# Weighted expert rows scattered to their tokens' places as tiles finish, with a plain-load end, and smaller GpSimd pieces in the attention

### What is the reference?

```python
x1 = attention_block(x)            # sliding-window softmax attention + linear attention, mixed
x2 = x1 + mlp(ln(x1)) + moe0(...)  # top-2 of 8 experts, hidden width 256
x3 = x2 + mixer(ln(x2))            # RWKV-like token mixer
# last: top-2 of 8 experts on the normalised rows, hidden width 512
out[token] = x3[token] + sum(w[token, k] * (gelu(h[token] @ w1[e_k]) @ w2[e_k]) for k in (0, 1))
```

### What does the change do?

In the second expert layer a row that is scattered takes two numbers with it, the place that its result has in a new buffer `yt_d` (slot, token) and its weight, so rows of `xs_d1` are 130 numbers wide. For that the normalised rows are written once for each of the two slots, and the ring that holds them is three blocks of 1024 tokens deep, not four. A finished tile is multiplied by the weights of its rows and scattered to `yt_d` by one indirect DMA of GpSimd; rows of padding go to places of their own. ScalarE and VectorE do the copies of the weights that GpSimd did. The end loads two slots of a group with one plain DMA, adds them to `X` and stores the group. The table of row numbers of the second layer falls away. In the attention, five GpSimd operations are cut into 2 or 4 pieces each, with their semaphore counts (`x0`, `low`, `lin_min`, `lin_res`). Some set-up semaphores are merged.

```diff
+        def send_rows(pool):
+            with pool.Fori(0, NT // XR) as k:
+                for s in range(XR):
+                    i = XR * k + s
+                    pool.wait_ge(S.my, NT + i + 1 + START)
+                    pool.wait_ge(S.gath[s % 4], sent_before(i, s))
+                    nc.gpsimd.indirect_dma_start(out=yt_d[:, :], out_offset=bass.IndirectOffsetOnAxis(ap=sent[:, s:s + 1], axis=0),
+                                                 in_=YB[s // 2][:, s % 2, :], in_offset=None).then_inc(S.gath[s % 4], 16)
...
+            def up_weights(i, s):                       # ScalarE
+                e = act.value_load(TB[1]["tab"][0:1, 1, bass.ds(i, 1)], min_val=0, max_val=EX - 1)
+                act.wait_ge(S.mup, first + i - 3 + START)
+                V.activation(WBU[s % 4], w_up[1][:, bass.ds(e, 1), :].rearrange("p a f -> p (a f)"), ACT.Copy).then_inc(S.wu1, 1)
...
             def result(i, s, k):                        # VectorE
...
-                    V.tensor_copy(y, psO[s % 2][:, 0, :]).then_inc(S.my, 1)
+                    dve.wait_ge(S.gath[s % 4], sent_before(XR * k, 0) + 16 * (s // 4) - 16)
+                    V.scalar_tensor_tensor(out=sent[:, s:s + 1], in0=TB[1]["i128"][:, bass.ds(i, 1)], scalar=pcol[:, 0:1], in1=XB[1][:, s, D:D + 1],
+                                           op0=ALU.add, op1=ALU.max)
+                    V.tensor_scalar(y, psO[s % 2][:, 0, :], XB[1][:, s, D + 1:D + 2], None, ALU.mult).then_inc(S.my, 1)
+            def down_weights(i, s):
+                    e = dve.value_load(TB[1]["tab"][0:1, 1, bass.ds(i, 1)], min_val=0, max_val=EX - 1)
+                    dve.wait_ge(S.mdn, first + i - 3 + START)
+                    V.tensor_copy(WBD[s], w_dn[1][:, bass.ds(e, 1), :].rearrange("p a f -> p (a f)")).then_inc(S.wd1, 1)
...
         def moe_load(sp, layer, i, s):
-            sp.wait_ge(S.xtp, NT * layer + i - XR + 1 + START)
+            if layer == 0:
+                sp.wait_ge(S.xtp, i - XR + 1 + START)
+            else:
+                sp.wait_ge(S.gath[s % 4], sent_before(i - XR, s) + 16)
...
         def tail_sp(sp):
+            for s in range(4):
+                sp.wait_ge(S.gath[s], 128 * NG // 4 + 16 * (NT // 4))
             for n in range(NG):
-                sp.dma_start(out_d[n], X[:, n * GT:(n + 1) * GT, :]).then_inc(S.out, 16)
+                sp.wait_ge(S.comb, 8 * NG + 2 * (n - 7) + START)
+                sp.dma_start(YT[n % 8].rearrange("p k j f -> p k (j f)"),
+                             yt_d[(NT + 1) * P:, :].rearrange("(k g p j) f -> g p k (j f)", k=2, p=P, j=GT)[n]).then_inc(S.xs[n % 8], 16)
-        def tail_pool(pool):
-            for n in range(NG):
-                gather(pool, 1, n, GL[n % 4], n % 4, 8 * (NG + n - 3) + START)
+        def tail_act(act):
+            for n in range(NG):
+                act.wait_ge(S.comb, 8 * NG + 2 * n + 2 + START)
+                act.dma_start(out_d[n], X[:, n * GT:(n + 1) * GT, :]).then_inc(S.out, 16)
         def tail_dve(dve):
             for n in range(NG):
-                combine(dve, 1, n, GL[n % 4], n % 4, NG // 4 + n // 4 + 1)
+                for k in range(2):
+                    V.tensor_tensor(xg, YT[n % 8][:, k], xg, ALU.add).then_inc(S.comb, 1)
...
         def mixer_apply(dve, n):
-                V.tensor_scalar(YN[b % 4][q][:, j, :], X[:, 2 * GT * b + i, :], mv2[b % 2][:, i, 0:1], rstd8[b % 2][:, i:i + 1],
-                                ALU.subtract, ALU.mult).then_inc(S.lna, 1)
+                V.tensor_scalar(y[:, j, :, 0:D], X[:, 2 * GT * b + i, :].unsqueeze(1).to_broadcast([P, 2, D]), mv2[b % 2][:, i, 0:1],
+                                rstd8[b % 2][:, i:i + 1], ALU.subtract, ALU.mult).then_inc(S.lna, 1)
+            V.tensor_copy(y[:, :, :, D], tid[:, :, n * GT:(n + 1) * GT].rearrange("p k j -> p j k")).then_inc(S.lna, 1)
+        def mixer_weights(dve, b):
+            dve.wait_ge(S.rt1, 29 * b + 29 + START)
+            for q in range(2):
+                V.tensor_copy(YN[2 * (b % 3) + q][:, :, :, D + 1], wk[1][:, n * GT:(n + 1) * GT, :])
...
-                V.tensor_tensor(X1[n % 2], XN[n % 4], bcb[:, :].unsqueeze(1).to_broadcast([P, GT, D]), ALU.add).then_inc(S.x0, 1)
+                for j in range(GT):
+                    V.tensor_tensor(X1[n % 2][:, j, :], XN[n % 4][:, j, :], bcb[:, :], ALU.add).then_inc(S.x0, 1)
...
+            def lowest():
+                for i in range(2):
+                    for h in range(2):
+                        c = slice(h * 2 * P, (h + 1) * 2 * P)
+                        V.tensor_tensor(parts[:, i, 2, c], res[:, i, c], parts[:, i, 1, c], ALU.subtract).then_inc(S.low, 1)
```

More of the change, by code:

```diff
@@ L46, in build @@
     hT_d = nc.dram_tensor("hT_d", [NG, P, GC], F32, kind="Internal").ap()
-    xs_d = [nc.dram_tensor(f"xs_d{i}", [EX * REG, D], F32, kind="Internal").ap() for i in range(2)]
-    ys_d = [nc.dram_tensor(f"ys_d{i}", [NT * P, D], F32, kind="Internal").ap() for i in range(2)]
+    ROW = D + 2
+    xs_d = [nc.dram_tensor(f"xs_d{i}", [EX * REG, (D, ROW)[i]], F32, kind="Internal").ap() for i in range(2)]
+    ys_d = nc.dram_tensor("ys_d", [NT * P, D], F32, kind="Internal").ap()
+    yt_d = nc.dram_tensor("yt_d", [(NT + 1) * P + 2 * B * L, D], F32, kind="Internal").ap()
     xr_d = nc.dram_tensor("xr_d", [NG, P, GT, D], F32, kind="Internal").ap()
@@ L61, in build @@
         wk = [sb(f"wk{i}", [P, TILES, 2]) for i in range(2)]
-        dt = [sb(f"dt{i}", [P, 2, TILES]) for i in range(2)]
+        dt0 = sb("dt0", [P, 2, TILES])
         didx = [[sb(f"didx{i}{j}", [P, 2, (1 + i) * GT], U32) for j in range(2)] for i in range(2)]
@@ L117, in build @@
         QS, KS = ([halves[2 * i + k].bitcast(BF16).rearrange("p (h t) -> p h t", h=H) for i in range(3)] for k in range(2))
-        VA = [sb(f"VA{i}", [P, GT, H, E + 1]) for i in range(3)]
-        VL = [sb(f"VL{i}", [P, GT, H, E + 1]) for i in range(3)]
+        VW = GT * H * (E + 1)
+        vals = sb("vals", [P, 6 * VW])
+        VA, VL = ([vals[:, (3 * k + i) * VW:(3 * k + i + 1) * VW].rearrange("p (j h e) -> p j h e", j=GT, h=H) for i in range(3)]
+                  for k in range(2))
         SB = [sb(f"SB{i}", [P, H, 32]) for i in range(2)]
@@ L196, in build @@
         xT = [carve(L + 4) for _ in range(2)]
-        YN = [[big[3][:, (2 * i + q) * GC:(2 * i + q + 1) * GC].rearrange("p (j f) -> p j f", j=GT) for q in range(2)] for i in range(4)]
+        HALF = GT * 2 * ROW
+        YN = [(vals, big[3])[i // 3][:, i % 3 * HALF:(i % 3 + 1) * HALF].rearrange("p (j k f) -> p j k f", j=GT, k=2) for i in range(6)]
         SG = carve(2, GC)
@@ L208, in build @@
         GB = [big[2][:, i * 2 * GC:(i + 1) * 2 * GC].rearrange("p (k j f) -> p k j f", k=2, j=GT) for i in range(4)]
-        GL = [big[3][:, i * 2 * GC:(i + 1) * 2 * GC].rearrange("p (k j f) -> p k j f", k=2, j=GT) for i in range(4)]
-        XB = xT[1][:, 0:L].rearrange("p (a t) -> p a t", t=P)
+        XB = [xT[1][:, 0:L].rearrange("p (a t) -> p a t", t=P), arena[:, 0:XR * ROW].rearrange("p (a t) -> p a t", t=ROW)]
         XTm = [carve(P) for _ in range(2)]
@@ L235, in build @@
         goes_on = carve(2 * GT * EX)
+        pad = carve(ROW)
+        sent = carve(XR).bitcast(U32)
+        tid = carve(2 * TILES).bitcast(I32).rearrange("p (k t) -> p k t", k=2)
+        YT = [big[2 + i // 4][:, i % 4 * 2 * GC:(i % 4 + 1) * 2 * GC].rearrange("p (k j f) -> p k j f", k=2, j=GT) for i in range(8)]
         MERGED = 7 * NG // 8
@@ L343, in build @@
             facc = counter("facc")
+            tids = counter("tids")
+            wu1 = counter("wu1")
+            wd1 = counter("wd1")
             scan1 = counter("scan1")
@@ L600, in destinations @@
             tiles = (1 + layer) * GT
-            base = 4 * n + START
+            base = (4 - layer) * n + START
             dve.wait_ge(S.dest[layer], base)
@@ L619, in destinations_end @@
             V.tensor_copy(didx[layer][n % 2][:, :, :], dtmp[:, :, 0:tiles]).then_inc(S.dest[layer], 1)
-            V.tensor_copy(dt[layer][:, :, n * tiles:(n + 1) * tiles], dtmp[:, :, 0:tiles]).then_inc(S.dest[layer], 1)
+            if layer == 0:
+                V.tensor_copy(dt0[:, :, n * tiles:(n + 1) * tiles], dtmp[:, :, 0:tiles]).then_inc(S.dest[0], 1)
         def scatter(pool, layer, n, slot, src):
             tiles = (1 + layer) * GT
-            pool.wait_ge(S.dest[layer], 4 * n + 4 + START)
+            pool.wait_ge(S.dest[layer], (4 - layer) * (n + 1) + START)
             pool.sem_inc(S.waits_alone, 1)
@@ L638, in clear_ends @@
                 nc.gpsimd.indirect_dma_start(out=xs_d[layer][:, :], out_offset=bass.IndirectOffsetOnAxis(ap=zidx[:, e:e + 1], axis=0),
[L639 removed]
+                                             in_=pad if layer else prod[:, :, :, :].rearrange("p a b c -> p (a b c)"),
+                                             in_offset=None).then_inc(S.zeros, 16)
         def totals(pe, layer, bank):
@@ L645, in totals @@
```

(79 more changed lines are left out.)

131 lines of the change are left out of this document (71 added, 60 removed).

### What did one profiled run look like?

How to read it: one execution, slowest core, us unless ns; L and a number is a source line. 1 busy time by engine, 2 the same in 40 slices (tenths; PEclk the granted TensorE clock), 3 DMA queues, 4 the chain that set the end, 5 groups by cost and what they waited for, 6 DMA issues and landing times.

```text
span 2370.4 us, 63308 instructions
## 1 busy us (share of the span) xinstructions
PE 1909.0 (81%) x20734; PEld 1259.9 (53%) x20734; DVE 1329.5 (56%) x4071; ACT 853.5 (36%) x1629; POOL 1500.5 (63%) x2118
## 2 busy tenths in 40 slices
PE   2569999999999999999999688899599939999100
PEld 1234555555555555455555477766355539999100
DVE  2346777866776766767777533343499842222122
ACT  1223444434443444434444344443245413333000
POOL 5544666755665666656664555567777766666676
PEclk9658989988997997979899899999899969999655
DMA  1553554535453645454542433343211112222232
GB/s 34 89 97 67 84 97 73 98 76 87 83 85 70 95 81 80 87 79 89 78 86 50 145 105 91 93 149 81 51 44 43 48 54 71 69 70 63 68 80 74
DMA packets 174347, 187.45 MB, mean 79 GB/s; under 512 B 26537, under 2 KB 152242, under 8 KB 171058
## 3 DMA queue, kind: packets, MB, share of 16 engines
q1 hardware_dynamic: 120242, 132.06, 28.9%
q0 software_dynamic: 16896, 34.64, 6.3%
q10 hardware_dynamic: 36992, 17.83, 2.5%
HBM read 110.52 MB, written 73.40 MB: 78 GB/s over the span
## 4 chain that ended last, share of the span: by engine, by line
PE 61%; POOL 15%; DVE 9%; issue 9%; DMA 2%; ACT 2%; POOLq 0%; SPq 0%; DVEq 0%; ACTq 0%
PE ring L794 9%; POOL big L874 9%; PE psA L2202 5%; PE psA L802 4%; PE psL L802 4%; POOL xs_d L629 3%; PE psL L2216 3%; PE psL L2213 3%; PE ring L2285 3%; PE ring L2281 3%; PE ring L2153 3%; PE ring L2145 2%; PE ring L2125 2%; DVE arena L1908 2%; PE ring L2231 2%
## 5 line engine op out<-in xcount | busy, mean ns | idle before, releaser
L1652 ACT ACTIVATE arena<-ring 128x512 f32<-128x512 f32 (+1 forms) x512 | 290.7, 570 | 577.4 <-PE psA L2202 434.1
L874 POOL DMA_INDIRECT big<-ys_d,arena x256 | 246.7, 964 | 94.9 <-issue 94.6
L1891 DVE TENSOR_REDUCE arena<-ring 128x3 f32<-128x480 f32 (+1 forms) x368 | 221.9, 603 | 98.0 <-PE ring L2153 52.6
L1552 POOL TENSOR_SCALAR_AFFINE_SELECT arena<-arena 128x256 f32<-128x256 f32 x224 | 105.4, 470 | 253.6 <-ACT arena L1652 251.9
L794 PE MATMUL ring<-arena 128*128 128x128 f32 x1632 | 239.6, 284 | 27.3 <-DVE arena L849 12.9
L1897 DVE TENSOR_TENSOR arena<-ring,tri 128x512 f32<-128x512 f32 x256 | 175.0, 684 | 144.1 <-PE ring L2184 143.4
L754 POOL COPY arena<-big 128x258 f32 (+1 forms) x272 | 138.1, 508 | 154.7 <-PE ring L794 52.3
L794 PEld LDWEIGHTS ring<-arena 128*128 128x128 f32 x1632 | 206.1, 194 | 54.2 <-issue 45.9
L1908 DVE TENSOR_TENSOR arena<-arena,keep 128x512 f32<-128x512 f32 x224 | 206.2, 921 | 15.0 <-ACT arena L1652 14.9
L891 DVE SCALAR_TENSOR_TENSOR X<-big,wk,X 128x128 f32<-128x128 f32 x256 | 73.0, 347 | 208.1 <-DMA big<-ys_d,arena 207.0
L2202 PE MATMUL psA<-arena,VA 128*9 128x128 f32 x3840 | 172.0, 293 | 0.9 <-POOL arena L1554 0.9
(11 more groups left out here) (367 smaller groups left out, 4572.4 us busy)
## 6 DMA issues: line engine op xcount, KB each, us to landing
part_d<-arena SPq DMA_DIRECT2D x64, 384.0 KB, 3.3
big<-part_d SPq DMA_DIRECT2D x154, 128.0 KB
arena<-xs_d SPq DMA_DIRECT2D x272, 64.0 KB, 1.8
ys_d<-big ACTq DMA_DIRECT2D x136, 128.0 KB, 1.9
X<-part_d SPq DMA_DIRECT2D x70, 128.0 KB
big<-part_d SPq DMA_DIRECT2D x22, 384.0 KB
arena<-in_L_attn_x_dram SPq DMA_DIRECT2D x32, 256.0 KB
big<-part_d SPq DMA_DIRECT2D x22, 256.0 KB
```

Source lines behind the costliest of these rows:

```text
L874: nc.gpsimd.indirect_dma_start(out=dst[:, k, j, :], out_offset=None, in_=ys_d[layer][:, :], in_offset=bass.IndirectOffsetOnAxis(ap=rows[:, ...
L1652: V.activation(PB[q % 4].rearrange("p a b c -> p (a b c)")[:, 0:n], src[:, 0:n], ACT.Exp, scale=RSQ)\
L1891: V.tensor_reduce(mmax[:, j, hs[0]:hs[-1] + 1], src.rearrange("p (h u) -> p h u", u=w), AX_X, ALU.max)\
```

### How long did it take before?

| what | before |
|---|---|
| median of 3 runs | 2377.72 us |
| profiled execution, its time / its span | 2372.11 / 2370.4 us |
| granted TensorE clock, mean | 0.87 of full |
| PE busy | 1909.0 us (81%) |
| POOL busy | 1500.5 us (63%) |
| DVE busy | 1329.5 us (56%) |
| ACT busy | 853.5 us (36%) |
| chain that ended last, PE / POOL | 61% / 15% of the span |

### Did it help?

The edit saved 4.9% of the run time.

The kernel after took 2255.70 us, the median of four runs (2242.67 to 2268.91), against 2376.43 us before, also the median of four (2353.07 to 2383.16): a ratio of 0.951 with a 95% interval of 0.941 to 0.961, so about 121 us less. Its profiled execution took 2243.52 us, span 2241.8 us. In the later experiments many runs of every kernel, the one before among them, came out 1.5 to 8% above the fastest of their kind at a lower granted clock, so single undisturbed times are given there, beside the stages of the profiles.

A forecast was written before the change was run, and what follows sets the result against it. The prediction took GpSimd to bound the end and TensorE the second expert layer and attention. It summed 2378 - 114 (end) + 9 (mixer) to 2273 us, with transitions 2275 us, range 2248 to 2312 us.

The forecast's parts named there:

- the end without gathers: Stretch after the last product: 169 us with 128 GpSimd gathers, estimated at 55 us without them, 114 us less.
- The rate of plain transfers: At the end: 12.6 MB of loads and stores at 300 GB/s take 42 us.
- The additions: At the end: 32 additions of 128x512, 0.68 us each, take 22 us under the transfers.
- The expert loop: Second expert layer: TensorE-bound at 2.0 us a tile; the pace was expected to hold.
- ScalarE's two passes: Second expert layer: a second 128x512 pass beside the 0.60 us gelu stays under 2.0 us a tile.
- The mixer: Stage where VectorE is busy 91 of 100 us: about 9 us later in all, after the overlapped part.
- VectorE's normalising pass: In the mixer: 64 passes of 0.38 us get twice the elements, perhaps 0.13 us more each.
- The attention: Attention stage: cut GpSimd pieces add instructions, but TensorE bounds it; counted as nothing.
- The strongest way to a slower kernel: Expert loop: ScalarE or VectorE can't keep 2.0 us; at 2.9 us a tile, 122 us more, about 2395 us; slower: chance 0.02.

### Why was the prediction right, and which of its steps were not?

The predicted time was 2275 us (2248 to 2312), the measured one 2255.7 us. **The main cause of the outcome is the one forecast: the end without gathers.** It shrank from 171.6 to 42.6 us, and with the attention left as it was, the rest of the change alone took 2273 and 2284 us with an end of 43.1 us, where the kernel before took 2374 and 2381 us on the same chip. That the sum came out near is partly luck, though: errors of both signs cancelled, and its terms are judged one by one.

*The end, forecast at 55 us after the last product and 114 us less: right in kind, too long by 15 us.* From the end of the last product it is 40.4 us, before 169.5. The rate of plain transfers was taken as 300 GB/s, from two slices of 12.5 us at 282 and 310 GB/s; cut into slices of 1.5 us, the same stretch of the kernel before stands at 294 to 399 GB/s while DMA is busy 0.9. The loads and stores of the new end together ran at 337 to 405 GB/s. The additions (22.2 us for 32) lay under them, as forecast. The gain is 129 us.

*The expert loop was to hold its pace: wrong, it costs 24.8 us.* The argument added up ScalarE's two passes (measured at 0.63 and 0.60 us) and found them under TensorE's time for a tile (put at 2.0 us, in fact 1.9), which is right. It left out that ScalarE's activation table, from which it computes its functions, is loaded anew at each turn of the hardware loop, once for the copy and once for the gelu: 32 loads of 1.28 us, two together before one gelu, so that TensorE stands idle for 1.4 us and 8 tiles take about 16.85 us instead of 15.17. With ScalarE's loop written out one load was left in that layer and the stage was back at 260.3 us, with TensorE busy 100 of 100 us. The figure of 1283 ns for a load is also that of the Trainium skill, *ScalarE: Activation LUTs*, section "What ACT_TABLE_LOAD costs", which adds 1380 ns of draining to it; the trace agrees with the load and shows no second part of that size at it, the load of the gelu's table starting 0.02 us after the copy's end and the gelu 0.01 us after the load's. By the same page, section "Table sets: the hidden batching unit", cheap functions such as copy are in every set; the written-out loop agrees, since its 136 copies and 136 gelus needed one load.

*The mixer, the token mixing ahead of the second expert layer, was to pay 9 us: right in kind, it paid 4 to 7.* The mean of VectorE's normalising pass, which writes twice the elements, went from 0.38 to 0.42 us, where 0.13 us more was forecast, and the mixer's scans span 4.2 us more, the stretch before them 2.7 us.

*The attention was counted as nothing because TensorE bounds it: this step failed, by 44.5 us.* What it left out is TensorE's clock. The same 15868 products kept TensorE busy 1170.1 us before and 1125.9 us after, at a mean granted clock of 0.86 and 0.90, while its idle time stayed at 189.6 and 189.3 us. TensorE's clock has two levels, 1.2 and 2.4 GHz; a granted clock between 0.5 and 1.0 is a stretch with some of each, and in the 100 us slices from 200 to 1200 us it stands at 0.81 to 0.94 before and mostly at 0.95 to 0.98 after. Cutting GpSimd's long operations did halve one of TensorE's waits (for VectorE, before a token-major product, 29.9 to 15.5 us), but others grew by as much. In three profiles with the smaller pieces and none of the rest the attention ended at 1339.0, 1344.2 and 1353.7 us, 6 to 21 us earlier, again by shorter busy time (1148 to 1158 us) with idle times of 191 to 196 us. The granted clock over the whole run was 0.876 to 0.897 in five undisturbed runs of such kernels, against 0.862 to 0.877 in six of the kernel before. That the pieces raise the clock is thus likely but not shown: two profiles of the kernel after show 1315 and 1317 us, yet the same attention, with only a later loop written out, took 1346.4 us. Why the kernel after was granted more is open.

*No step spoke of the first expert layer: it lengthened by 12.8 us.* GpSimd copies the weights there, and its loop of four tiles took 5.8 us a turn before and 6.3 us after. The pieces put 192 more instructions ahead of that loop; with 64 more on top, which do nothing, the turn was 5.8 us again and the layer came back from 216.3 to 207.2 us, so GpSimd's loop sets the pace there. Alone, the pieces thus nearly give back what the attention gains: 2353 to 2371 us, the kernel before 2353 to 2385 us. Beside the rest of the change they went with more: without them it took 2273 and 2284 us, with them 2245 to 2259 us on the same chip. How much of that is the pieces' and how much the clock's is open.

In sum the forecast missed +25 and +13 on the one side, -15 and -44.5 on the other; that the errors had both signs is why the total held, and that is luck. The strongest way to a slower kernel, a loop at 2.9 us a tile, did not come; the engine that it named, ScalarE, did fall behind, but to 2.1 us a tile.

### What carries over to other kernels?

Work that an end does by address (gather, weight, add) can be done by the producer's send while another engine is the bound; what is left then runs at the rate of plain transfers. When an engine takes over a second kind of work in a hardware loop, count what it reloads at the head of a turn, not only the passes, and when the profile names the releaser of a wait, check that it belongs to the same tile. In a stage in which TensorE is 92% busy, compare its busy time and its idle time separately: one wait can halve while the idle time stays, and the same products can take less at a higher granted clock. Stages that nobody edited should be compared too: here one moved by 13 us with what stood ahead of its loop.

### What did the runs show that was not expected?

- A hardware loop of GpSimd changed its mean turn with nothing but instructions put ahead of it: the first expert layer took 203.4 us before, 216 to 217 us with 192 instructions more ahead of it (five profiles), 207.2 us with 256 more.
- At the head of ScalarE's hardware loop a table was loaded for a plain copy, though in the written-out stream copies and gelus ran with one load between them: 32 loads against one.
- Plain loads of 512 KB and stores of 256 KB together moved 337 to 405 GB/s; the old end, indirect gathers and the same stores, moved 75 GB/s in the mean.
- The same attention code ended at 1315.2, 1316.8 and 1346.4 us in three profiles, at granted clocks of 0.91, 0.91 and 0.89 between 100 and 1200 us. After the last product, with TensorE idle, the clock went to its level of 1.2 GHz: the stretch from 2200 us on has a mean of 0.54.
- TensorE's idle time in the attention was 188 to 196 us in all eight profiles, with one of its waits halved or not; its busy time for the same products ranged from 1126 to 1170 us.
